# Graph network kernel: each group's edge counts are added to its bucket's row by GpSimd, in place of a carry through the matmuls and a copy

**Profiler page.** How to read it: one execution, slowest core, us unless ns; L and a number is a source line. 1 busy time by engine, 2 the same in 40 slices (tenths; PEclk the granted TensorE clock), 3 DMA queues, 4 the chain that set the end, 5 groups by cost and what they waited for, 6 DMA issues and landing times.

```text
span 3500.4 us, 31845 instructions
## 1 busy us (share of the span) xinstructions
PE 3026.3 (86%) x12190; PEld 1974.8 (56%) x12190; DVE 1750.4 (50%) x3058; ACT 764.0 (22%) x1104; POOL 847.8 (24%) x630
## 2 busy tenths in 40 slices
PE   3988399998999998999989999985484798898999
PEld 0255257775557775577764577762252465565655
DVE  9999334553245542355442345531689879312111
ACT  0154212222212222122221122220210111212121
POOL 5722213343213342233332233430103100000100
PEclk9999699999999999999999999998697799799899
DMA  2000200000100000000001000002343455101000
GB/s 72 1 1 1 92 13 1 25 1 19 39 13 1 25 1 30 27 13 1 25 19 35 17 1 25 1 19 70 98 126 99 124 141 141 51 14 47 13 0 30
DMA packets 64571, 128.45 MB, mean 37 GB/s; under 512 B 8615, under 2 KB 9006, under 8 KB 64421
## 3 DMA queue, kind: packets, MB, share of 16 engines
q1 hardware_dynamic: 59029, 114.91, 11.1%
q0 software_dynamic: 5392, 11.52, 1.0%
HBM read 117.58 MB, written 8.81 MB: 36 GB/s over the span
## 4 chain that ended last, share of the span: by engine, by line
PE 69%; DVE 14%; issue 6%; DVEq 5%; ACT 3%; SPq 1%; DMA 1%; POOL 1%; POOLq 0%; ACTq 0%
PE ps L1300 14%; PE ps L1309 12%; PE ps L1393 9%; PE ps L1512 7%; DVEq L936 4%; PE ps L1431 3%; PE ps L1366 3%; PE ps L1381 3%; PE ps L1383 3%; PE ps L1382 3%; PE ps L1384 3%; DVE big L934 3%; PE ps L1504 2%; DVE onehot_src L790 2%; PE ps L1334 2%
## 5 line engine op out<-in xcount | busy, mean ns | idle before, releaser
L584 POOL TENSOR_TENSOR pacc<-pacc,prob 125x628 f32<-125x628 f32 (+1 forms) x288 | 406.3, 1411 | 383.0 <-DVE prob L886 383.0
L1309 PE MATMUL ps<-yT,w 128*128 128x416 f32 (+1 forms) x1152 | 427.9, 530 | 7.6 <-ACT yT L1100 5.4
L1393 PE MATMUL ps<-prob,big 125*128 125x314 f32 x1280 | 392.5, 428 | 4.6 <-DVE prob L886 4.6
L1512 PE MATMUL ps<-pieces,counts_r 125*125 125x512 f32 x1400 | 362.7, 415 | 26.1 <-DVE x L961 15.6
L848 DVE CUSTOM_DVE_ANT_0 ps<-ps,typed 125x628 f32<-125x628 f32 x320 | 260.0, 823 | 232.6 <-PE ps L1366 232.4
L1143 ACT ACTIVATE prob<-ps 125x628 f32<-125x628 f32 x320 | 221.9, 693 | 631.0 <-PE ps L1384 631.0
L1309 PEld LDWEIGHTS ps<-yT,w 128*128 128x128 f32 x1152 | 223.5, 196 | 193.8 <-issue 181.5
L1512 PEld LDWEIGHTS ps<-pieces,counts_r 125*125 125x125 f32 x1400 | 265.2, 190 | 119.4 <-DVE x L961 22.2
L886 DVE SCALAR_TENSOR_TENSOR prob<-prob,typed 125x628 f32<-125x628 f32 x320 | 259.9, 812 | 122.9 <-ACT prob L1143 122.9
L1300 PE MATMUL ps<-w,yT 128*125 128x512 f32 x640 | 292.2, 603 | 11.8 <-DVE pieces L948 11.1
L1381 PE MATMUL ps<-qk_hi 128*125 128x314 f32 x640 | 294.5, 460 | 0.0
(11 more groups left out here) (199 smaller groups left out, 4256.5 us busy)
## 6 DMA issues: line engine op xcount, KB each, us to landing
basis<-in_basis SPq DMA_DIRECT2D x240, 256.0 KB, 2.7
w<-in_m_w SPq DMA_DIRECT2D x8, 1024.0 KB, 6.6
w<-in_wv SPq DMA_DIRECT2D x5, 1024.0 KB, 5.6
w<-in_wq SPq DMA_DIRECT2D x5, 1024.0 KB, 5.4
w<-in_wk SPq DMA_DIRECT2D x5, 1024.0 KB, 5.3
oT<-in_cw SPq DMA_DIRECT2D x9, 512.0 KB, 6.7
w<-in_wo SPq DMA_DIRECT2D x4, 1024.0 KB, 5.4
ct_d<-typed SPq DMA_DIRECT2D x5, 610.4 KB
```

The costliest lines, as they stand in the source:

```text
L584: nc.gpsimd.tensor_tensor(pacc[:, c0:c0 + nn], pacc[:, c0:c0 + nn], prob[:, n % 3, p0:p0 + nn], ALU.add).then_inc(psum_done, 1)
L1309: last = mm(lin_ps(job, 128, nn), weight[:, k, m * 128:(m + 1) * 128], lhs[:, k, c0:c0 + nn], start=(k == 0), stop=(k == KD - 1))
L1393: last = mm(o_halves[:, b, :], vrow[:, t, h * DH:(h + 1) * DH], prob[:, n % 3, b * QUARTER:(b + 1) * QUARTER], start=(t == 0), stop=(t == ...
L1512: last = mm(lin_ps(job, P, D), counts_r[:, slot, k, :], pieces[:, piece, k, :], start=(self_ is None and k == 0 and piece == 0), stop=(k = ...
```

**Starting point.**

| | before |
|---|---|
| time, median of 3 | 3502.07 us |
| the profiled execution, its time | 3502.29 us |
| its span in the profile | 3500.4 us |
| PE / DVE / ACT / POOL busy in the span | 3026.3 / 1750.4 / 764.0 / 847.8 us |
| first onehot_dst of group 0 starts | 153.67 us |
| last copy to `typed` ends | 357.90 us |
| 185.00 to 202.00 us (preparation after group 10): PE, DVE, POOL busy | 2.70, 14.29, 3.88 us |
| silu on VectorE (after group 30), L757 to L761 | 259.71 to 269.97 us |
| 276.00 to 304.00 us: PE, DVE, ACT, POOL busy | 28.00, 27.66, 15.50, 8.90 us |

**Task.**

```python
_o = jnp.argsort(dst, stable=True); src = src[_o]; dst = dst[_o]
edge_type_2 = jax.random.randint(key13, (20000,), 0, 2)
...
ex    = jnp.exp(scores - smax[src])                              # attention layer, 4 blocks
out   = segment_sum(attn[:, :, None] * v[dst], src, N)
sums  = segment_sum(beta[dst], src, N)                           # mean layer
msg   = where(edge_type == 0, msgs[0], msgs[1]); agg = segment_sum(msg, row, N)   # typed layer
summed = segment_sum(x[src], dst, N)                             # last layer
```

**Patch.** GpSimd no longer copies the group's counts to the bucket's row but adds them to what is there (`typed` was already set to zero at the start). The `carry` matrix, the `same` flags, the three carry matmuls of each group and their semaphores go away, and ScalarE waits for the group's own matmuls.

```diff
-                nc.gpsimd.tensor_copy(typed[:, bass.ds(place, N // 2)],
-                                      run[:, g % RUNS, :].bitcast(I32)).then_inc(bucket_placed, 1)
+                rows = typed[:, bass.ds(place, N // 2)].bitcast(F16)
+                nc.gpsimd.tensor_tensor(rows, rows, run[:, g % RUNS, :], ALU.add).then_inc(bucket_placed, 1)
...
-            V.tensor_tensor(same[:], bk[:, 0:GROUPS], bk[:, 1:GROUPS + 1], ALU.is_equal)
...
-                act.wait_ge(*((group_full, g) if g else (onehot_used, STEPS)))
+                act.wait_ge(onehot_used, STEPS * (g + 1))
                 if g >= RUNS:
                     act.wait_ge(bucket_placed, g - RUNS + 1)
                 A.activation(run[:, g % RUNS, :], ps[0:P, (g % 2) * 1536:(g % 2) * 1536 + N], ACT.Copy).then_inc(run_ready, 1)
-                if g + 1 < GROUPS:
-                    A.activation(carry[:, (g + 1) % 2, :], ident16[:], ACT.Copy, scale=same[0:P, g:g + 1]).then_inc(carry_ready, 1)
...
-                                  onehot_src[:, n % 4, c0:c0 + nn], start=(j == 0), stop=(g == 0 and j == STEPS - 1))
+                                  onehot_src[:, n % 4, c0:c0 + nn], start=(j == 0), stop=(j == STEPS - 1))
                     last.then_inc(onehot_used, 1)
-                if g:
-                    pe.wait_ge(carry_ready, g)
-                    pe.wait_ge(run_ready, g)
-                    for c0, nn in WIDE:
-                        last = mm(ps[0:P, (g % 2) * 1536 + c0:(g % 2) * 1536 + c0 + nn], carry[:, g % 2, :],
-                                  run[:, (g - 1) % RUNS, c0:c0 + nn], start=False, stop=True)
-                    last.then_inc(group_full, 1)
```

More of the change, by code:

```diff
@@ L231, in build @@
         edge_placed = sem("edge_placed")
-        carry_ready = sem("carry_ready")
         onehot_ready = sem("onehot_ready")
         onehot_used = sem("onehot_used")
-        group_full = sem("group_full")
         run_ready = sem("run_ready")
@@ L313, in build @@
         slot_hot = sa("slot_hot", [P, 4, 2, SLOTS], F16)
-        carry = sa("carry", [P, 2, P], F16)
         ident16 = sa("ident16", [P, P], F16)
@@ L345, in build @@
         bk = sa("bk", [128, GROUPS + 1], F32)
-        same = sa("same", [128, GROUPS], F32)
         placef = sa("placef", [128, GROUPS], F32)
```

**Forecast.** GpSimd was to bound the one-hot stage: 21 us after the second pause, some 3 us before it, 2.3 for the last add less 0.6 for the last carry, +26 us: 3528 us, 8 times in 10 between 3508 and 3564.

**Outcome.** The edit cost 3.1% of the run time.

The kernel became slower: 3610.08 us median (3608.83 to 3617.16, 8 runs) against 3502.17 (3497.62 to 3506.64, 8 runs), a ratio of 1.031 with a 95% interval of 1.0299 to 1.0322. The profiled execution took 3611.55 us, with a span of 3609.5 us.

What follows compares the result with a forecast made beforehand.

Steps and rivals of the forecast that it cites:

- VectorE sets the stage's pace at 2.86 us a group: One-hot stage: VectorE builds one-hots without a gap, 2.86 us from one group's onehot_dst to the next.
- taking the carry matmuls away gains next to nothing: One-hot stage, TensorE: only about 0.6 us gained for the last group and perhaps 1 us after each pause.
- The price of the add, 2.55 to 3.8 us: GpSimd's f16 add of 125x1250, priced from such an instruction elsewhere in the kernel: median 2986 ns, minimum 2548.
- The factor of 1.28 for the copy's mean over its shortest: GpSimd's copy while VectorE runs: mean 1.28 times its shortest, applied to the add to give 2.55 to 3.8 us.
- the load of the row's address: GpSimd, before each add: 0.71 us from the end of ScalarE's eviction to the copy's start.
- some 3.6 us a group in all: GpSimd's time a group in the one-hot stage: 3.1 to 4.3 us, likeliest 3.6.
- GpSimd becomes the slowest engine: One-hot stage: at likeliest 3.6 us a group GpSimd is slowest of four engines, 0.74 us over 2.86.
- holds ScalarE through the four buffers: One-hot stage: with only four run buffers GpSimd holds back ScalarE, then TensorE and VectorE.
- The pauses absorb part of the cost: One-hot stage: two pauses, 17 and about 12 us, let GpSimd catch up on earlier groups, all but some 3 us.
- what the last add ends later arrives whole: End of the one-hot stage: last add ends 2.3 us later than a copy; what follows waits for the last bucket_placed.
- The strongest way to the other side: GpSimd: address load hides behind the running add, which takes 2.55 us; GpSimd stays under 2.86, kernel about 3500 us.

**Why the prediction was wrong.**

The main cause of the loss is that a one-hot instruction of VectorE that falls due while GpSimd's add runs gets going only when the add has ended. Behind 53 of the 59 adds one such instruction ended at a nearly fixed time after the add (342 to 349 ns, or 533 to 538 for the kind with two inputs). The adds take 2.45 us each in the mean, and VectorE, whose pace sets that stage, spent 284.2 us busy in it instead of 192.1, on the same work. With the copy put back and everything else of the change kept, the kernel took 3505.7 us against 3610.1; with VectorE's one-hot instructions reading their input as five separate pieces, a form that isn't held, the add stayed and the kernel took 3566.7, though each of these instructions was slower by itself (0.856 us against 0.54).

- **That VectorE sets the stage's pace at 2.86 us a group, so that taking the carry matmuls away gains next to nothing:** right. With the copy kept and the carry taken out the kernel took 1.0013 times the time before (interval 1.0003 to 1.0022). But the 2.86 wasn't all VectorE's own: with no GpSimd instruction beside it a group took 2.52 us, and behind 51 of the 59 copies of the kernel before an onehot_src already ended 339 to 343 ns after the copy.
- **The price of the add, 2.55 to 3.8 us:** too high. It took 2.27 us alone and 2.45 in the mean. The same operation elsewhere in the kernel, whose median of 2.99 us I took, ran beside VectorE instructions that had held it up. The factor of 1.28 for the copy's mean over its shortest was also a little low: the shortest of the 59 copies took 694 ns, so it is 1.32.
- **That the load of the row's address comes on top, some 3.6 us a group in all:** wrong. Where adds stood in a queue, 0.18 us passed from the end of one to the start of the next. GpSimd could have placed a group in 2.63 us, under VectorE's 2.86.
- **That GpSimd becomes the slowest engine and holds ScalarE through the four buffers:** this is the step that failed. The profile puts down 6.0 us of ScalarE's waits to GpSimd in the whole stage, and even there the buffer had been free for at least 10.7 us; GpSimd was idle for more than half of the stage. I counted that GpSimd's instructions get longer while VectorE runs, and not the other direction: I left VectorE's pace at 2.86 us, while its busy time in the stage rose by 92 us. The forecast of 3528 us (at most 3564) was right in direction, for the wrong reason, and a quarter of the loss.
- **The pauses absorb part of the cost, and what the last add ends later arrives whole:** the second half held (the rest of the kernel took 3148 us against 3143). The first did not matter, as GpSimd had no lasting backlog to absorb.
- **The strongest way to the other side, that GpSimd stays under 2.86 us and the kernel keeps its time:** its condition came true, and its conclusion didn't.

The trace of the kernel before had the evidence, in the window of the very instruction that I took the price from. There, VectorE's scalar_tensor_tensor (two inputs from SBUF), by line, in the stretch just before GpSimd's ten subtractions and then during them:

```profile
L934 DVE SCALAR_TENSOR_TENSOR big<-basis,big x96: 743/747/754, 2570.6 to 2653.4; 128x512 f32<-128x512 f32 x96
```

```profile
L934 DVE SCALAR_TENSOR_TENSOR big<-basis,big x11: 747/2830/3027, 2660.3 to 2685.5; 128x512 f32<-128x512 f32 x11
```

From 0.747 to 2.83 us: one VectorE instruction for each of GpSimd's, ending 547 to 552 ns after it in all ten, each waiting for the other. At 2 us for each of 59 adds that is an estimate of 118 us, where VectorE's busy time then rose by 92 and the stage by 103.

The Trainium skill, in "SBUF — State Buffer", section "Who interferes with whom", says that VectorE in one of its modes with two ports, or with two inputs from SBUF while GpSimd reads SBUF, shares a pair of ports with GpSimd, and that whichever begins first has the pair for its whole instruction while the other is blocked. This case agrees: a onehot_dst (0.66 us when undisturbed) that was issued 0.26 us after an add had begun ended 0.54 us after the add did. The same section says that a VectorE instruction with at most one input from SBUF, outside those modes, does not contend; here 121 of 236 such instructions began while an add ran, and none passed 0.872 us.

What the lower clock adds isn't separated. VectorE's idle time in the stage rose by 11 us (23.2 against 12.1), of which 6.4 are waits for TensorE, whose twelve matmuls of a group then took 4.4 us in place of 2.3. With the carry kept and the add the clock was 0.82 and VectorE's busy time the same, so the clock isn't what makes VectorE busy. Directly it can account for no more than those 11 us; whether it shifts instructions into the adds wasn't tested.

**What to carry to other kernels.**

Work moved to an idle GpSimd is not free for a VectorE that sets the pace, if VectorE's instructions are of a form that is held. Before moving it, look up in the trace what VectorE's instructions do while a GpSimd instruction of that length runs: the maximum beside the median of a line (1037 against 537 ns here even with the short copy) shows it at once. Price the move by putting what it adds to GpSimd's busy time on VectorE as well: here the adds' 144.5 us in place of the copies' 53.9 went with 92 us more on VectorE, and 91.2 us of copies of 1250 f16 elements, 37.3 more, with 28.7 more. And take the price of an instruction from a place where its neighbour is quiet, or say which neighbour it had.

**What the runs showed of the hardware.**

- The hold goes both ways. The add took 2270 ns at the least and up to 3042 beside VectorE; the int32 copy had a median of 711 ns beside the slower form of the one-hots and 980 in the kernel before.
- GpSimd's copy takes longer with more elements in the same bytes: 2500 bytes a partition took 694 ns at the least as 625 int32 and 1216 as 1250 f16.
- VectorE's tensor_scalar over 1250 f16 took 0.537 us with both sides as one unbroken row, and 0.856 when its input was five pieces of 250 that lie apart. "VectorE: DVE Perf Modes" of the Trainium skill, section "What auto-detection actually checks", has the mode with two ports need outermost dimensions that are both even or equal; five pieces into one row of 1250 are neither, and the trace agrees in that these instructions were slower and no longer held.
- Not every VectorE instruction is held: two adds (311.61 to 313.88 us and 314.20 to 316.47) ran wholly within a RECIPROCAL of 16x1250 fp32, which took 7.95 us as it did in the kernel before with no add beside it, and both took the 2.27 us that is the add's shortest.
- Losing 25.8 us of matmuls in a stage of about 203 us changed neither its time nor, to speak of, its granted clock (0.94 to 0.93). With the adds, TensorE waited 111 us for VectorE in the stage and the granted clock was 0.77; with the adds and the slower one-hots it waited 80 us and the clock was 0.92.
